# Second layer of a two-layer transformer: the quads at which the feed-forward's steps stand

## The chip, the core and the metric

The kernel runs on one core of one Trainium2 chip. A core has TensorE (PE, matmuls; PEld are its weight loads), VectorE (DVE), ScalarE (ACT), GpSimd (POOL) and SyncE (SP, which here issues DMAs), each with an instruction queue of its own that runs in order, and they wait for each other by semaphores. The metric is the device time of one execution in microseconds (us); less is better.

## The reference

Input x has 16 batches of 512 rows of 128. Each of two layers adds an attention and a feed-forward to it:

```
x = x + _L0_attn_ref(_layernorm(x, axis=-1), ...)   # 16 heads of 8, causal
x = x + _L0_ffn_ref(_layernorm(x, axis=-1), ...)    # 8 experts, the best 2 for each row
x = x + _L1_attn_ref(_layernorm(x, axis=-1), ...)   # 16 heads of 8, no mask
x = x + _L1_ffn_ref(_layernorm(x, axis=-1), ...)    # the part that the change touches
```

The second feed-forward rounds its inputs to a 4-bit grid, in blocks of 16 with a scale each:

```
def fp4_quant_dequant(x):      # per block of 16
    scale = maximum(max(abs(x)) / 6, 1e-12)
    q = GRID[searchsorted(MID, abs(x / scale))] * sign(x) * scale
def fp4_linear(x, w):  return fp4_quant_dequant(x) @ fp4_quant_dequant(w).T
h = silu(fp4_linear(x, w_gate)) * fp4_linear(x, w_up)       # 128 -> 352
return fp4_linear(h, w_down)                                # 352 -> 128
```

## The kernel before

It runs in three stages: the first layer's attention with the choice of experts, the experts, and the second layer (`layer_one`). Only the last one is touched.

`layer_one` goes through quads. A quad is four heads (a group, g) by 128 query rows (t), so a batch has 16 quads and the 16 batches 256 (`QUADS` = 16, `NB` = 16, `TT` = 4, `G` = 4). In slot s, PE does for quad s the matmuls whose row maxima DVE takes (L1581, reduced at L1818), and for quad s - 10 (`F = AHEAD` = 10) the scores that ACT turns into probabilities (L1592, exp at L1727); then it multiplies the probabilities of quad s - 11 with v (L1604). All other work of a batch is laid into slots by tables that give for each step an offset: the step of batch b runs in slot 16b + offset. `MIDDLE` stands between the second and the third exp matmul of a slot, `END` behind its matmuls, and `ACT_WORK`, `DVE_WORK` and `POOL_WORK` behind everything else of their engine's slot, in the order of the list; `SP_WORK` orders the DMAs. Each engine walks through the same slots and writes its own queue from them, so the tables fix the order on each engine, and semaphores alone decide the time.

PSUM is used in two rings. DVE's ring (`s`) has two pairs of banks: a pair that PE fills for a row maximum, for attention's output (`out`) or for `up` comes free when DVE has read it. ACT's ring (`t`) has three banks: `exp`, `gate`, `turn`, `down`, `qk`, `v`, `xnT`, `xqT` and `rowmax` go through them and come free when ACT has read them. For the n-th use of a ring PE waits until the use before it in the same bank has been read.

The steps of one batch's second half, in the order in which they need each other (line of the work; engine):

- `out` (L1637 PE, L1828 and L1833 DVE): attention's output of a group, turned and divided by its sums. The fourth group is in slot F + 18.
- `add_x` (L1483 POOL), `stats4` (L1854, L1858 DVE), `factors4` (L1493 to L1506 POOL), `normalise4` (L1779 ACT): residual and layer norm.
- `xlargest`, `xquotient`, `xraised`, `xlowered` (L219, L225, L231, L236, L253, L259 DVE), with `xsizes` between quotient and raised (L241 ACT) and `xscales`, `xq` (L265, L269 POOL): 4-bit rounding of the norm. The same lines serve h.
- `xqT` (L1644 PE, L1752 ACT), `gate` (L1651 PE, L1756 ACT with its Silu), `up` (L1658 PE, L1839 and L219 DVE): the two wide products.
- `hinverse`, `hquotient`, `hraised`, `hlowered` (DVE), `hsizes` (L241 ACT), `hscales`, `hq` (POOL): rounding of h, 1408 elements in each of 128 partitions.
- `turn` (L1668 PE, L1761 ACT), `down` in two halves (L1678 PE, L1765 ACT), `add_down` (L1520 POOL), `store` (SP).

In the same slots stand the steps that prepare the next batch: `gather`, `combine` (POOL, the experts' rows, L1404 to L1419), `stats` (L1854 DVE), `factors` and `normalise` (L1428 to L1449 POOL), `xnT`, `qk` (L1618 PE, L1739 ACT), `v` (L1623, L1743), `split` (L1457 to L1463 POOL), and for each group `split_max` (L1473 to L1479 POOL) and `rowmax` (L1630 PE, L1748 ACT). They stay where they are. Their places modulo 16 that matter here: `stats` 12, `factors` 13, `normalise` 15, `v` 0, `qk` 7 and 8, `split` 8 and 9, `combine` 10 and 11.

The first lines below are the waits of `sizes` and of `normalise4`; both are instructions of ACT's queue.

```
    def sizes(self, act, base, sized):
        act.wait_ge(self.step, (base + 4))       # the quotient
    ...
            def normalise4(b):
                act.wait_ge(ln4_step, LN * (b + 1))   # the last of factors4
```

Of the kernel before, what the change touches and what calls it, by code (L numbers as in the profile page):

```python
# [31 lines left out]
TT = S // P  # L32
# [3 lines left out]
G = 4  # L36
# [14 lines left out]
QUADS = G * TT  # L51
# [246 lines left out]
class Uses:  # L298
# [32 lines left out]
    def due(self, table, s):  # L331

        found = []
        for kind, k, offset in table:
            b, rest = divmod(s - offset, QUADS)
            if rest == 0 and 0 <= b < self.NB and b in self.only.get(kind, (b,)):
                found.append((kind, b, k))
        return found
# [21 lines left out]
def layer_zero(nc, m, psum, dram, NB):  # L360
# [16 lines left out]
        ("xnT", 0, -18), ("attnT", 0, F + 20), ("x2T", 0, F + 29)]  # L377
    END = [("v", 0, -3), ("qk", 0, -14), ("qk", 1, -13), ("proj", 0, F + 21), ("gate", 0, F + 31), ("rank", 0, F + 36),
           ("count", 0, F + 39)]
    ACT_WORK = [("normalise2", 0, F + 26), ("normalise2", 1, F + 27), ("ratio", 0, F + 34)]  # L380
    DVE_WORK = [("stats", 0, -24), ("stats2", 0, F + 22), ("best", 0, F + 32), ("which", 0, F + 33), ("chosen", 0, F + 34),
                ("find", 0, F + 36), ("before", 0, F + 37), ("shares", 0, F + 38)]
# [7 lines left out]
    FIRST, LAST = -30, QUADS * (NB - 1) + F + 40  # L390
    uses = Uses(NB, MIDDLE, END, RING, FIRST, LAST, F, ONLY, False)
    at, due = uses.at, uses.due
# [4 lines left out]
    with ExitStack() as ctx:  # L397
# [246 lines left out]
        def _(pe):  # L644
# [131 lines left out]
            for s in slots:  # L776
                e, a = uses.exp_quad(s), uses.max_quad(s)
                for j in range(HG):
# [16 lines left out]
                    if a is not None:  # L795
                        scores_for_max(a, j)
                for kind, b, k in due(END, s):
                    if kind == "qk":
# [13 lines left out]
        def _(act):  # L812
# [59 lines left out]
            for s in slots:  # L872
                for j in range(HG):
# [6 lines left out]
                    if uses.exp_quad(s) is not None:  # L880
                        exp(uses.exp_quad(s), j)
                for kind, b, k in due(END, s):
                    if RING[kind] == "t":
                        read(kind, b, k)
                for kind, b, k in due(ACT_WORK, s):
                    if kind == "normalise2":
# [5 lines left out]
        def _(dve):  # L892
# [131 lines left out]
            for s in slots:  # L1024
                for j in range(HG):
# [4 lines left out]
                    if uses.max_quad(s) is not None:  # L1030
                        take_max(uses.max_quad(s), j)
                for kind, b, k in due(END, s):
                    if RING[kind] == "s":
                        read(kind, b, k)
                for kind, b, k in due(DVE_WORK, s):
                    if kind == "stats":
# [245 lines left out]
def layer_one(nc, m, psum, dram, NB, out):  # L1282
# [6 lines left out]
    NC = len(CHUNKS)  # L1289
    LN = 7  # L1290
    F = AHEAD
# [1 line left out]
    RING = {"xnT": "t", "qk": "t", "v": "t", "rowmax": "t", "out": "s",  # L1293
            "xqT": "t", "gate": "t", "up": "s", "turn": "t", "down": "t"}
    MIDDLE = [("rowmax", g, 4 * g + 6) for g in range(G)] + [
        ("xnT", 0, -15), ("xqT", 0, F + 32)] + [("turn", k, F + 44) for k in range(NC)]
    END = [("out", g, F + 4 * g + 6) for g in range(G)] + [("v", 0, 0), ("qk", 0, -9), ("qk", 1, -8)] + [("gate", t, F + 33) for t in range(2)] + [("up", 0, F + 33)] + [
        ("gate", t, F + 33) for t in range(2, TT)] + [("up", 1, F + 33), ("down", 0, F + 45), ("down", 1, F + 53)]
    ACT_WORK = [("normalise4", 0, F + 24), ("xsizes", 0, F + 27), ("hsizes", 0, F + 36)]
    DVE_WORK = [("stats", 0, -20), ("stats4", 0, F + 22), ("xlargest", 0, F + 25), ("xquotient", 0, F + 26),  # L1300
                ("xraised", 0, F + 28), ("xlowered", 0, F + 29), ("hinverse", 0, F + 34), ("hquotient", 0, F + 35),
                ("hraised", 0, F + 37), ("hlowered", 0, F + 38)]
    POOL_WORK = [("split_max", g, 4 * g + 5) for g in range(G)]
    POOL_WORK += [("gather", k, -30 + (0, 1, 3, 4)[k // 2]) for k in range(2 * TT)]
    POOL_WORK += [("combine", 0, -22), ("combine", 1, -21), ("factors", 0, -19), ("normalise", 0, -17),
                  ("split", 0, -8), ("split", 1, -7), ("add_x", 0, F + 21), ("factors4", 0, F + 23),
                  ("xscales", 0, F + 26), ("xq", 0, F + 30), ("hscales", 0, F + 34), ("hq", 0, F + 39), ("add_down", 0, F + 55)]
    SP_WORK = [("max_out", g, 4 * g + 7) for g in range(G)] + [("parts", 0, -6), ("parts", 1, -5)]
    SP_WORK += [("stack", g, (-4, -2, 1, 5)[g]) for g in range(G)] + [("store", 0, F + 56)]
    FIRST, LAST = -30, QUADS * NB + F + 41  # L1310
    uses = Uses(NB, MIDDLE, END, RING, FIRST, LAST, F, {}, True)
    at, due = uses.at, uses.due
    slots = range(FIRST, LAST)

    with ExitStack() as ctx:
# [6 lines left out]
        stats, mean_var, rstd = sb("stats", [P, TT, 6]), sb("mean_var", [P, TT, 2]), sb("rstd", [P, 4, TT])  # L1322
        xn, xnT = sb("xn", [P, TT, E]), sb("xnT", [P, S])
# [8 lines left out]
        stats4, mean_var4, rstd4 = sb("stats4", [P, TT, 6]), sb("mean_var4", [P, TT, 2]), sb("rstd4", [P, 4, TT])  # L1332
        xn4, xq, xqT = sb("xn4", [P, TT * E]), sb("xq", [P, TT * E]), sb("xqT", [P, S])
        h, hq, hqT = sb("h", [P, TT * HID]), sb("hq", [P, TT * HID]), sb("hqT", [P, NC, S])
# [382 lines left out]
        def _(act):  # L1717
# [65 lines left out]
            for s in slots:  # L1783
# [9 lines left out]
                for kind, b, k in due(END, s):  # L1793
                    if RING[kind] == "t":
                        read(kind, b, k)
                for kind, b, k in due(ACT_WORK, s):
                    if kind == "normalise4":
# [7 lines left out]
        def _(dve):  # L1805
# [55 lines left out]
            for s in slots:  # L1861
# [3 lines left out]
                for kind, b, k in due(END, s):  # L1865
                    if RING[kind] == "s":
                        read(kind, b, k)
                for kind, b, k in due(DVE_WORK, s):
                    xb, hb = QUANT_STEPS * b, QUANT_STEPS * b
# [110 lines left out]
```

## Time and profile before

| | us |
|---|---|
| median of 3 runs (lowest, highest) | 2290.62 (2287.9, 2296.34) |
| the profiled execution | 2289.21 |
| its span, first to last instruction | 2287.5 |
| PE busy in it | 1965.4 (86%) |
| DVE busy | 1588.3 (69%) |
| ACT busy | 1395.9 (61%) |
| POOL busy | 1078.2 (47%) |

The profile records one execution: when each instruction began and ended on each engine, and from the semaphores who ended an engine's idle time. Busy shares are means over three stages with different limits, so a change in the second layer is read from stretches of that stage. Ends of matmuls are modelled, and neighbours overlap a little in the record.

### The profile page before, as it was taken

What the parts mean: (1) busy time and instruction counts of PE and PEld (TensorE: products, weight loads), DVE (VectorE), ACT (ScalarE), POOL (GpSimd) and SP (SyncE); (2) the same over time, 40 slices, a digit from 0 to 9 for tenths busy, and PEclk for the clock granted to TensorE, in tenths of its full rate; (3) what the DMA queues carried; (4) which work ended last, traced back from release to release, by engine and by line L of the source; (5) the groups of instructions that cost most, each with busy time, mean ns of one, the idle gap of its engine ahead of it and who ended that gap; (6) DMA issues with size and microseconds to landing.
All of it is one profiled execution on the core that took longest, in us unless ns stands there. A gap on an engine that the chain in (4) does not pass through costs nothing.

```text
span 2287.5 us, 45032 instructions
## 1 busy us (share of the span) xinstructions
PE 1965.4 (86%) x13445; PEld 991.6 (43%) x13603; DVE 1588.3 (69%) x4202; ACT 1395.9 (61%) x3097; POOL 1078.2 (47%) x1777
## 2 busy tenths in 40 slices
PE   2999999999999939999827889899888999998984
PEld 1455455554555419989701223233333333333333
DVE  3888887887878633332127788878888888888844
ACT  0466666666666624444305777777777777777772
POOL 6433646547464250000065555666656656664222
PEclk7899999999999969999958999999999999999997
DMA  5232223222232025544312222222222122221100
GB/s 176 81 96 68 86 76 92 73 73 86 77 92 76 25 68 144 142 135 140 109 57 73 68 61 62 63 61 61 62 64 67 58 62 61 63 59 53 55 6 14
DMA packets 167649, 174.15 MB, mean 76 GB/s; under 512 B 42545, under 2 KB 126193, under 8 KB 167281
## 3 DMA queue, kind: packets, MB, share of 16 engines
q1 hardware_dynamic: 157776, 153.87, 22.7%
q0 software_dynamic: 8192, 16.79, 2.6%
q8 instruction: 112, 1.84, 0.4%
q14 instruction: 129, 1.05, 0.2%
q10 hardware_dynamic: 1440, 0.60, 0.1%
HBM read 120.30 MB, written 49.28 MB: 74 GB/s over the span
## 4 chain that ended last, share of the span: by engine, by line
PE 23%; DVE 15%; issue 5%; ACT 3%; POOL 2%; SPq 1%; DMA 1%; another core or an unknown queue 0%; ACTq 0%; DVEq 0%; POOLq 0%
DVE l_rowmax L1818 9%; PE bank L1604 6%; PE bank L1592 5%; PE pair L1581 3%; PE bank L1678 2%; PE bank L1651 2%; PE pair L1658 2%; DVE l_hq L236 2%; PE bank L1618 1%; DVE l_stats L1854 1%; DVE l_hq L259 1%; ACT l_probs L1727 1%; POOL l_chosen_rows L1404 1%; PE bank L1668 1%; DVE l_h L1839 1%
## 5 line engine op out<-in xcount | busy, mean ns | idle before, releaser
L1818 DVE TENSOR_REDUCE l_rowmax<-pair 128x2 f32<-128x1024 f32 x512 | 596.9, 1215 | 142.9 <-PE pair L1581 142.9
L1727 ACT ACTIVATE l_probs<-bank 128x512 f32<-128x512 f32 x1024 | 554.1, 602 | 94.3 <-PE bank L1592 66.7
L907 DVE CUSTOM_DVE_ANT_0 pair<-pair,mask_rows_q 128x512 f32<-128x512 f32 (+3 forms) x1024 | 475.8, 517 | 96.8 <-PE pair L667 90.3
L823 ACT ACTIVATE l_probs<-bank 128x256 f32<-128x256 f32 (+3 forms) x769 | 307.6, 444 | 106.7 <-PE bank L679 102.9
L667 PE MATMUL pair<-k_stack,q_stack 96*128 96x512 bf16 (+3 forms) x1024 | 314.8, 312 | 25.2 <-DVE l_rowmax L907 14.7
L1592 PE MATMUL bank<-q_stack,k_stack 128*128 128x512 bf16 x930 | 298.9, 388 | 33.1 <-ACT l_probs L1727 12.0
L1604 PE MATMUL bank<-l_probs,v_aug 128*32 128x512 f32 x2048 | 277.8, 614 | 4.2 <-ACT l_oT L1772 2.5
L1581 PE MATMUL pair<-k_stack,q_stack 64*128 64x512 bf16 x1024 | 177.6, 393 | 94.5 <-DVE l_rowmax L1818 64.1
L677 PE MATMUL bank<-q_stack,k_stack 128*128 128x384 bf16 (+3 forms) x720 | 212.8, 299 | 0.2
L691 PE MATMUL bank<-l_probs,v_aug 128*32 128x512 f32 (+3 forms) x2048 | 191.8, 447 | 20.2 <-ACT l_probs L823 17.5
L1592 PEld LDWEIGHTS bank<-q_stack,k_stack 128*128 128x128 bf16 x1024 | 74.9, 97 | 252.1 <-ACT l_probs L1727 136.3
L679 PE MATMUL bank<-mask_rows_k,ident_bf 128*128 128x128 bf16 x769 | 166.6, 219 | 3.9 <-DMA q_stack<-l_rowmaxT 0.5
L667 PEld LDWEIGHTS pair<-k_stack,q_stack 96*128 96x128 bf16 x1024 | 100.2, 98 | 115.7 <-DVE l_rowmax L907 47.4
L1581 PEld LDWEIGHTS pair<-k_stack,q_stack 64*128 64x128 bf16 x1024 | 39.6, 94 | 243.5 <-DVE l_rowmax L1818 138.4
L1404 POOL DMA_INDIRECT l_chosen_rows<-rows_out,l_slot_now x128 | 126.2, 986 | 39.9 <-issue 28.1
L907 DVE DVE_READ_ACCUMULATOR2_ANT l_rowmax<- 128x1 f32 x1024 | 143.1, 140 | 0.0
L616 POOL DMA_INDIRECT rows_in<-l_xn,l_slot x128 | 127.8, 999 | 31.3 <-issue 29.5
L1274 DVE TENSOR_TENSOR experts_y<-bank,b 128x256 f32<-128x256 f32 x72 | 30.4, 422 | 160.3 <-PE bank L1198 160.3
L1198 PEld LDWEIGHTS bank<-w,experts_hT 128*128 128x128 f32 x1152 | 139.1, 192 | 3.9
L1402 POOL COPY l_slot_now<-slots 128x8 int32<-128x8 int32 x16 | 3.0, 186 | 291.8 <-POOLq L1106 291.8
L1198 PE MATMUL bank<-w,experts_hT 128*128 x1152 | 140.1, 275 | 0.0
L823 ACT ACTIVATE l_probs<-pair 128x384 f32<-128x384 f32 (+3 forms) x255 | 113.0, 443 | 38.1 <-PE pair L679 35.2
(286 smaller groups left out, 3370.2 us busy)
## 6 DMA issues: line engine op xcount, KB each, us to landing
q_stack<-scratch SPq DMA_DIRECT2D x192, 96.0 KB
k_stack<-scratch SPq DMA_DIRECT2D x192, 96.0 KB
experts_w<-in_w SPq DMA_DIRECT2D x72, 256.0 KB, 2.5
q_stack<-scratch SPq DMA_DIRECT2D x320, 48.0 KB
k_stack<-scratch SPq DMA_DIRECT2D x320, 48.0 KB
scratch<-l_q_parts SPq DMA_DIRECT2D x32, 384.0 KB, 2.5
scratch<-l_k_parts SPq DMA_DIRECT2D x32, 384.0 KB, 2.6
experts_rows<-rows_in SPq DMA_DIRECT2D x72, 128.0 KB, 2.2
```

What stands on the lines that cost most here:

```text
L667: nc.tensor.matmul(bank[:, 0:keys(t)], q_stack[b % 2][0:MAXROW, h_, t * P:(t + 1) * P], k_stack[b % 2][0:MAXROW, h_, 0:keys(t)], start=Tru ...
L677: nc.tensor.matmul(bank[:, first(t):S], k_stack[b % 2][:, h_, t * P:(t + 1) * P], q_stack[b % 2][:, h_, first(t):S], start=True, stop=False)
L679: nc.tensor.matmul(bank[:, first(t):first(t) + P], ident_bf[:, :], m["mask_rows_k"][:, :], start=False, stop=True).then_inc(t_mm, 1)
L691: last = nc.tensor.matmul(pv_bank[j * VW:(j + 1) * VW, first(t):S], v_aug[b % 2][:, t, g * HG + j, :], probs[:, (a * HG + j) % PSLOTS, fir ...
L823: nc.scalar.activation(probs[:, (a * HG + j) % PSLOTS, c0:S], bank[:, c0:S], ACT.Exp, scale=SCALE).then_inc(t_read, 1)
L907: nc.vector.tensor_tensor_reduce(scores, scores, m["mask_rows_q"][:, S - keys(t):S], 1.0, LOWEST, ALU.add, ALU.max, rowmax[:, g % 2, c:c + ...
L1198: last = nc.tensor.matmul(y_bank[j % 2][:, s * E:(s + 1) * E], hT[j % 2][:, c, s * P:(s + 1) * P], m["w2"][:, e, c, :], start=c == 0, stop ...
L1581: last = nc.tensor.matmul(banks[:, half * S:(half + 1) * S], q_stack[b % 2][rows, h_, t * P:(t + 1) * P], k_stack[b % 2][rows, h_, :], sta ...
L1592: nc.tensor.matmul(bank[:, :], k_stack[b % 2][:, h_, t * P:(t + 1) * P], q_stack[b % 2][:, h_, :], start=True, stop=True).then_inc(t_mm, 1)
L1604: last = nc.tensor.matmul(pv_bank[j * VW:(j + 1) * VW, :], v_aug[b % 2][:, t, g * HG + j, :], probs[:, (a * HG + j) % PSLOTS, :], start=t ...
L1727: nc.scalar.activation(probs[:, (a * HG + j) % PSLOTS, :], bank[:, :], ACT.Exp, scale=SCALE).then_inc(t_read, 1)
L1818: nc.vector.tensor_reduce(largest, banks[:, :].rearrange("p (k n) -> p k n", k=2), X_AXIS, ALU.max).then_inc(s_read, 1)
```

## The change

Six lines of tables in `layer_one` change. The offsets of the feed-forward's steps become smaller, from `add_x` (F + 21 to F + 19) to `store` (F + 56 to F + 40), and the number of slots (`LAST`) becomes 16 less. No step is added, taken away or rewritten.

```diff
--- before.py
+++ after.py
@@ -1293,21 +1293,21 @@
     RING = {"xnT": "t", "qk": "t", "v": "t", "rowmax": "t", "out": "s",
             "xqT": "t", "gate": "t", "up": "s", "turn": "t", "down": "t"}
     MIDDLE = [("rowmax", g, 4 * g + 6) for g in range(G)] + [
-        ("xnT", 0, -15), ("xqT", 0, F + 32)] + [("turn", k, F + 44) for k in range(NC)]
-    END = [("out", g, F + 4 * g + 6) for g in range(G)] + [("v", 0, 0), ("qk", 0, -9), ("qk", 1, -8)] + [("gate", t, F + 33) for t in range(2)] + [("up", 0, F + 33)] + [
-        ("gate", t, F + 33) for t in range(2, TT)] + [("up", 1, F + 33), ("down", 0, F + 45), ("down", 1, F + 53)]
-    ACT_WORK = [("normalise4", 0, F + 24), ("xsizes", 0, F + 27), ("hsizes", 0, F + 36)]
-    DVE_WORK = [("stats", 0, -20), ("stats4", 0, F + 22), ("xlargest", 0, F + 25), ("xquotient", 0, F + 26),
-                ("xraised", 0, F + 28), ("xlowered", 0, F + 29), ("hinverse", 0, F + 34), ("hquotient", 0, F + 35),
-                ("hraised", 0, F + 37), ("hlowered", 0, F + 38)]
+        ("xnT", 0, -15), ("xqT", 0, F + 26)] + [("turn", k, F + 34) for k in range(NC)]
+    END = [("out", g, F + 4 * g + 6) for g in range(G)] + [("v", 0, 0), ("qk", 0, -9), ("qk", 1, -8)] + [("gate", t, F + 27) for t in range(2)] + [("up", 0, F + 27)] + [
+        ("gate", t, F + 27) for t in range(2, TT)] + [("up", 1, F + 27), ("down", 0, F + 35), ("down", 1, F + 37)]
+    ACT_WORK = [("normalise4", 0, F + 21), ("xsizes", 0, F + 22), ("hsizes", 0, F + 29)]
+    DVE_WORK = [("stats", 0, -20), ("stats4", 0, F + 20), ("xlargest", 0, F + 22), ("xquotient", 0, F + 22),
+                ("xraised", 0, F + 23), ("xlowered", 0, F + 23), ("hinverse", 0, F + 28), ("hquotient", 0, F + 29),
+                ("hraised", 0, F + 30), ("hlowered", 0, F + 31)]
     POOL_WORK = [("split_max", g, 4 * g + 5) for g in range(G)]
     POOL_WORK += [("gather", k, -30 + (0, 1, 3, 4)[k // 2]) for k in range(2 * TT)]
     POOL_WORK += [("combine", 0, -22), ("combine", 1, -21), ("factors", 0, -19), ("normalise", 0, -17),
-                  ("split", 0, -8), ("split", 1, -7), ("add_x", 0, F + 21), ("factors4", 0, F + 23),
-                  ("xscales", 0, F + 26), ("xq", 0, F + 30), ("hscales", 0, F + 34), ("hq", 0, F + 39), ("add_down", 0, F + 55)]
+                  ("split", 0, -8), ("split", 1, -7), ("add_x", 0, F + 19), ("factors4", 0, F + 21),
+                  ("xscales", 0, F + 23), ("xq", 0, F + 24), ("hscales", 0, F + 28), ("hq", 0, F + 32), ("add_down", 0, F + 38)]
     SP_WORK = [("max_out", g, 4 * g + 7) for g in range(G)] + [("parts", 0, -6), ("parts", 1, -5)]
-    SP_WORK += [("stack", g, (-4, -2, 1, 5)[g]) for g in range(G)] + [("store", 0, F + 56)]
-    FIRST, LAST = -30, QUADS * NB + F + 41
+    SP_WORK += [("stack", g, (-4, -2, 1, 5)[g]) for g in range(G)] + [("store", 0, F + 40)]
+    FIRST, LAST = -30, QUADS * (NB - 1) + F + 41
     uses = Uses(NB, MIDDLE, END, RING, FIRST, LAST, F, {}, True)
     at, due = uses.at, uses.due
     slots = range(FIRST, LAST)
```

Modulo 16 the steps before and now stand in these slots (F is 10):

| step | before | now |
|---|---|---|
| add_x, stats4, factors4, normalise4 | 15, 0, 1, 2 | 13, 14, 15, 15 |
| xlargest, xquotient, xsizes, xraised, xlowered | 3, 4, 5, 6, 7 | 0, 0, 0, 1, 1 |
| xq, xqT, gate and up | 8, 10, 11 | 2, 4, 5 |
| hinverse, hquotient, hsizes, hraised, hlowered | 12, 13, 14, 15, 0 | 6, 7, 7, 8, 9 |
| hq, turn, down, add_down | 1, 6, 7 and 15, 1 | 10, 12, 13 and 15, 0 |

ACT, from the load of Silu's table on (l_h is h, l_hq its quotient, l_probs the probabilities). Before:

```order
L1756 ACT_TABLE_LOAD
L1756 ACTIVATE l_h<-bank 128x352 x4
L1727 ACT_TABLE_LOAD
L1727 ACTIVATE l_probs<-bank 128x512 x10
L1748 COPY l_rowmaxT<-bank 48x128
L1727 ACTIVATE l_probs<-bank 128x512 x2
L241 ACTIVATE l_h<-l_hq 128x1408
```

Now:

```order
L1756 ACT_TABLE_LOAD
L1756 ACTIVATE l_h<-bank 128x352 x4
L1727 ACT_TABLE_LOAD
L1727 ACTIVATE l_probs<-bank 128x512 x2
L1748 COPY l_rowmaxT<-bank 48x128
L1727 ACTIVATE l_probs<-bank 128x512 x3
L1772 COPY l_oT<-bank 128x512
L1727 ACTIVATE l_probs<-bank 128x512 x3
L1739 ACTIVATE l_q_f<-bank 128x512
L241 ACTIVATE l_h<-l_hq 128x1408
```

Between the gates and hsizes (L241) stood twelve exps, three quads; now there are eight, and a copy of attention's sums and the read of q.

DVE in the same place, behind the reads of up (l_rowmax are the row maxima, two instructions a quad). Before:

```order
L1818 TENSOR_REDUCE l_rowmax<-pair 128x2 x2
L1828 RECIPROCAL l_recip<-pair 128x16
L1833 TENSOR_TENSOR l_attn<-pair,l_recip 128x4x32
L1854 BN_STATS l_stats<-x_res 128x6 x4
L1858 BN_AGGR l_mean_var<-l_stats 128x2 x4
L225 TENSOR_SCALAR l_h_scales<-l_h_scales 128x88
L231 RECIPROCAL l_h_scales<-l_h_scales 128x88
L1818 TENSOR_REDUCE l_rowmax<-pair 128x2 x2
L236 TENSOR_TENSOR l_hq<-l_h,l_h_scales 128x1408
```

Now:

```order
L1818 TENSOR_REDUCE l_rowmax<-pair 128x2 x2
L225 TENSOR_SCALAR l_h_scales<-l_h_scales 128x88
L231 RECIPROCAL l_h_scales<-l_h_scales 128x88
L1818 TENSOR_REDUCE l_rowmax<-pair 128x2 x2
L236 TENSOR_TENSOR l_hq<-l_h,l_h_scales 128x1408
```

The quotient (L236) stands two quads behind up in both; attention's read and the next batch's stats no longer lie between.

POOL, from the last of `factors` to the first of `factors4` (L1446 and L1449 normalise, L1483 add_x, L1473 to L1479 split_max). Before:

```order
L1439 TENSOR_TENSOR l_rstd<-l_rstd 128x4
L1446 TENSOR_TENSOR l_xn<-x_res,l_rstd 128x512
L1449 TENSOR_TENSOR l_xn<-l_xn,l_rstd 128x512
L1483 TENSOR_TENSOR x_res<-x_res,l_attn 128x512
L1473 CAST l_rowmax_parts<-l_rowmax 128x16
L1475 TENSOR_TENSOR l_rowmax_rest<-l_rowmax,l_rowmax_parts 128x16
L1477 CAST l_rowmax_parts<-l_rowmax_rest 128x16
L1479 TENSOR_TENSOR l_rowmax_parts<-l_rowmax_rest,l_rowmax_parts 128x16
L1493 TENSOR_SCALAR l_rstd<-l_mean_var 128x4
```

Now:

```order
L1439 TENSOR_TENSOR l_rstd<-l_rstd 128x4
L1483 TENSOR_TENSOR x_res<-x_res,l_attn 128x512
L1446 TENSOR_TENSOR l_xn<-x_res,l_rstd 128x512
L1449 TENSOR_TENSOR l_xn<-l_xn,l_rstd 128x512
L1493 TENSOR_SCALAR l_rstd<-l_mean_var 128x4
```

add_x went ahead of normalise, and factors4 follows normalise directly, ahead of the split of the last group's maxima.

## Rows read from the trace of the kernel before

**Rows 1.** Windows: length, busy us by engine (PE, PEld, DVE, ACT, POOL), granted clock, DMA share, GB/s.
```profile
1748.23:1812.90 64.67, 58.37 (x344) 20.94 (x348) 53.90 (x72) 48.98 (x96) 40.71 (x60) 1.00 0.21 63
...
1800.00:2000.00 200.00, 179.38 (x1042) 63.74 (x1058) 165.05 (x224) 149.34 (x287) 123.65 (x183) 0.99 0.21 62
...
1873.81:1877.22 3.41, 3.41 (x14) 1.09 (x13) 3.24 (x3) 1.13 (x3) 1.55 (x2) 0.50 0.03 4
```

**Rows 2.** Waits, 1500 to 2150 us: waiter <- waited for, us in total, times, longest.
```profile
PE pair L1581 <- DVE l_rowmax L1818: 41.5, 60, 0.9
```

**Rows 3.** Timeline of PE: start, us, line, operation, out<-in, count [idle before <-releaser].
```profile
1776.28 1.50 PE L1678 MATMUL bank<-w_down_T,l_hqT 128*128 128x128 f32 x12
...
1781.57 0.59 PE L1592 MATMUL bank<-q_stack,k_stack 128*128 128x512 bf16 x2
...
1784.23 0.60 PE L1592 MATMUL bank<-q_stack,k_stack 128*128 128x512 bf16 x2
...
1798.93 0.38 PE L1592 MATMUL bank<-q_stack,k_stack 128*128 128x512 bf16 x1
...
1808.96 0.61 PE L1592 MATMUL bank<-q_stack,k_stack 128*128 128x512 bf16 x2
...
1812.16 0.38 PE L1592 MATMUL bank<-q_stack,k_stack 128*128 128x512 bf16 x1
...
1873.63 0.90 PE L1592 MATMUL bank<-q_stack,k_stack 128*128 128x512 bf16 x2
...
1878.41 0.38 PE L1592 MATMUL bank<-q_stack,k_stack 128*128 128x512 bf16 x1
...
2208.51 0.61 PE L1592 MATMUL bank<-q_stack,k_stack 128*128 128x512 bf16 x1 [2.39 <-ACT l_probs L1727]
```

**Rows 4.** Timeline of ACT, one batch and the end.
```profile
1776.48 0.60 ACT L1739 ACTIVATE l_q_f<-bank 128x512 f32<-128x512 f32 x1 [0.82 <-PE bank L1618]
...
1800.53 1.09 ACT L1727 ACTIVATE l_probs<-bank 128x512 f32<-128x512 f32 x2 [0.31 <-PE bank L1592]
...
1806.35 1.38 ACT L241 ACTIVATE l_h<-l_hq 128x1408 f32<-128x1408 f32 x1 [0.35 <-DVE l_hq L236]
...
2206.33 1.65 ACT L1779 ACTIVATE l_xn<-x_res,l_rstd 128x128 f32<-128x128 f32 x4 [1.29 <-POOL l_rstd L1506]
...
2254.61 0.63 ACT L241 ACTIVATE l_xn<-l_xq 128x512 f32<-128x512 f32 x1 [2.68 <-DVE l_xq L236]
```

**Rows 5.** Timeline of DVE, one batch and the end.
```profile
1799.15 0.24 DVE L1828 RECIPROCAL l_recip<-pair 128x16 f32<-128x16 f32 x1
...
1800.54 0.38 DVE L1858 BATCH_NORM_AGGREGATE l_mean_var<-l_stats 128x2 f32<-128x6 f32 x4
...
1803.86 2.46 DVE L236 TENSOR_TENSOR l_hq<-l_h,l_h_scales 128x1408 f32<-128x1408 f32 x1
...
2238.38 0.29 DVE L1833 TENSOR_TENSOR l_attn<-pair,l_recip 128x128 f32<-128x128 f32 x1
...
2244.70 0.86 DVE L1854 BATCH_NORM_STATS2 l_stats<-x_res 128x6 f32<-128x128 f32 x4
```

**Rows 6.** Timeline of POOL, an early batch and a steady one.
```profile
1296.37 0.19 POOL L1493 TENSOR_SCALAR l_rstd<-l_mean_var 128x4 f32<-128x4 f32 x1 [3.36 <-DVE l_mean_var L1858]
...
1752.42 1.48 POOL L1493 TENSOR_SCALAR l_rstd<-l_mean_var 128x4 f32<-128x4 f32 x1 [3.80 <-DVE l_mean_var L1858]
...
1756.56 2.59 POOL L269 TENSOR_TENSOR l_hq<-l_hq,l_h_scales 128x1408 f32<-128x1408 f32 x1
...
1803.80 1.04 POOL L1446 TENSOR_TENSOR l_xn<-x_res,l_rstd 128x512 f32<-128x512 f32 x1
...
1807.18 1.26 POOL L1483 TENSOR_TENSOR x_res<-x_res,l_attn 128x512 f32<-128x512 f32 x1
```

**Rows 7.** Instructions of a line or tile: count, ns min/median/max, first and last start.
```profile
L1449 POOL TENSOR_TENSOR l_xn<-l_xn,l_rstd x16: 1038/2300/2303, 1159.6 to 2066.4; 128x512 f32<-128x512 f32 x16
...
L236 DVE TENSOR_TENSOR l_hq<-l_h,l_h_scales x16: 1615/2450/2456, 1349.5 to 2267.4; 128x1408 f32<-128x1408 f32 x16
```

## Prediction

> **What bounds the kernel now.** I read first the page's 40 slices: the second layer fills about the second half of them, evenly until the last two, in which DVE's share and the clock drop; there no row maximum is left to take. I call these the steady part and the end. Then the busy times of one batch of the steady part, from its first row maximum to that of the next batch [rows 1]: 64.67 us, in which PE is busy 58.37, DVE 53.90, ACT 48.98 and POOL 40.71. PE carries the period and stands idle for 64.67 - 58.37 = 6.30 us of it. Then who ends that idle time: over the ten batches between 1500 and 2150 us PE's row-maximum matmuls waited 41.5 us for DVE to empty a pair of PSUM banks [rows 2], so 4.15 us a batch. The reader is to see that DVE, less busy than PE on the whole, gets more than a quad's worth of extra work in some quads, and PE waits there. A quad with nothing extra takes PE 2.66 us, from 1781.57 to 1784.23 [rows 3]. Last, the order on ACT, DVE and POOL round the feed-forward, since these are in-order queues: an instruction that waits holds everything behind it. I count quads modulo 16, so quad 12 of a batch is the one in which its group 3 comes out.
>
> **What the change moves.** No instruction is added or removed. The work of the feed-forward is spread otherwise over the quads, and three of its handovers lose slack. The absolute value of the h quotient (hsizes, ACT) stood one quad behind the quotient (hquotient, DVE) and now stands in the same quad; the same for xsizes and xquotient; and normalise4 (ACT) now stands in the same quad as factors4 (POOL). In each, ACT waits at its own queue's head with the next quad's exps behind it, and PE, whose ring has three banks, can run three uses ahead and then waits for ACT. The trace of before shows such a case once: near the end, where quads are short, ACT waited 1.29 us for factors4 before normalise4 and spent 1.65 us on it [rows 4], and PE stood still for 2.39 us [rows 3]. So PE's idle time is about ACT's wait plus its operation less 0.55 us. I price the steps for one batch, as idle time of PE.
>
> **normalise4.** The chain starts where DVE ends stats in quad 12, at 1800.54 + 0.38 = 1800.92 [rows 5], 2.0 us after PE began quad 13 (1798.93) [rows 3]. POOL then has factors, 2.88 us (to 1803.80), add_x 1.26, normalise and factors4 [rows 6]. Normalise takes 2 x 1.04 = 2.1 us alone, but 3.4 us in the steady part, where its second half has a median of 2.30 [rows 6, 7]. Factors4 takes 4.14 us (1752.42 to 1756.56), of which the first operation is 1.48; the same operation took 0.19 at 1296.37 [rows 6]. The long forms stand where DVE runs a pass of the h quantiser beside them, the short ones where it does not; behind the change no such pass stands beside these two. So the chain is 2.88 + 1.26 + 2.1 + 2.85 = 9.1 us by the short forms and 11.7 by the long. ACT gets to normalise4 after quads 13, 14 and 15: three plain quads, two halves of down at 1.6 each (quad 15 has 3.20 us from its third exp to the next quad, 1808.96 to 1812.16 [rows 3], and I estimate that 1.6 of them, some six tenths of a plain quad, would be there without down), and 0.2 for a transposition, 11.4 in all; less the 2.0, plus 0.4 for a copy, is 9.8. Wait 0 or 1.9, idle time of PE 1.1 or 3.0. I take **1.5**, near the short forms.
>
> The Trainium skill says why there are two durations (SBUF — State Buffer, Who interferes with whom): a DVE instruction with two SBUF inputs and a GpSimd instruction that reads SBUF exclude each other, and the one that started first keeps the port to its end. The trace agrees: 2.30 against 1.04 us and 1.48 against 0.19. By that rule the short forms hold here; without it I would have to put in 3.0.
>
> **xsizes.** The nearest row is in the end again: with DVE free, ACT waited 2.68 us between normalise4 and xsizes [rows 4]. Now ACT fills some of this with four exps and a copy of v, while DVE has first to read the next batch's attention output. Between 0 and 2.7; I take **1.5**.
>
> **hsizes.** In before the quotient ended at 1803.86 + 2.46 = 1806.32 [rows 5], in quad 13 of DVE's order, and ACT had ended the exps of its quad 13 at 1800.53 + 1.09 = 1801.62 [rows 4]. Had sizes stood in that quad, ACT would have waited 4.7 us. Of this go: attention's read and stats, which no longer lie between (1799.15 to 1800.92, 1.77 [rows 5]); 0.83, since the quotient takes 1.62 at best where it has no POOL work beside it (median 2.45 [rows 7]); and some 1.4, since ACT now reads q ahead of sizes, which ends 0.8 us after PE's projection (1776.28 to 1777.08 [rows 3, 4]), and PE has a transposition more in these quads. That leaves a wait of 0.7 to 1.1, and sizes itself takes 1.38 [rows 4]. PE gets here earlier than in the row of the end, so the idle time is 2.0 to 2.6, and 3.4 with the long quotient. I take **2.3**.
>
> **What DVE still holds up.** Its passes over h come in quads 6 to 9 now, one each, 0.9 to 1.6 us over a plain quad where PE has 0.4 to spare. They are further from attention's read and stats than before, so I put less than the 4.15 of [rows 2]: between 1.0 and 4.15, taken at **2.3**. **turn** (PE, quad 12) waits for hq (POOL, quad 10, 2.59 us [rows 6]), which stands behind split and combine and may come late: 0 to 2.6, taken at **1.0**. Small gaps: **0.6**.
>
> Sum: 1.5 + 1.5 + 2.3 + 2.3 + 1.0 + 0.6 = 9.2 against 6.30 now, **+2.9 us a batch**. Not all ends can come together; I use +0.9 to +5. Moved at no cost: hscales, xscales, add_down and store, whose engines (POOL, SP) have idle time around them. SP's store is issued when add_down is done; behind it in that queue stands max_out of the next group, one quad later.
>
> **Clock.** A longer wait of PE has a second price. In before PE got half its clock, 0.50, from 1873.81 to 1877.22 [rows 1], behind a stretch with several waits for DVE; from the third exp of that quad 15 to the next quad it took 1873.63 to 1878.41, 4.78 us, against 3.20 in another batch [rows 3]: 1.58 a fall. The wait of 2.39 near the end had PE's next matmuls slow as well. Falls are rare now (the mean from 1800 to 2000 us is 0.99 [rows 1], which is that one fall); with a wait of over 2 us in every batch I put one a batch, 0 to 2.
>
> **The whole.** Fourteen batches have their feed-forward inside the steady part: 14 x 2.9 = 41, and 14 x 1.58 less some 2 that before pays already = 20. At the end, stats4 of the last batch stands behind the h passes of the batch before: it began at 2244.70, 6.0 us after attention's last write (2238.38 + 0.29) [rows 5]. Behind the change these passes are done by then, -6 + 1.4 for add_x, so about -5. The rest of the last batch's chain is as long as before: being 16 quads sooner over saves nothing there, since empty quads take no time. Against it one more turn and down falls into the steady part, 4.8 us, of which 3 come back behind it: +2. Sum: +41 + 20 - 3 = +58 on the profiled execution's 2289.21 (its span of 2287.50 and 1.7 around it; the median of the runs, 2290.62, is 1.4 higher): **2347 us**.
>
> **Rivals.** (1) *Faster: DVE's bunching was all there was.* If the quotient ends before ACT has read q, hsizes waits for nothing, and PE's 4.15 shrinks to 1.0: the batch gains some 1.6, 14 x 1.6 + 3 = 25, **2264 us**. It decides at a quotient that ends at most 0.8 us after PE begins quad 8; my working has 1.4 to 1.9. For it: DVE's work is spread more evenly. Against it: the 4.7 us above. Chance 0.09. (2) *Waits change places*: hsizes costs 2, xsizes and turn nothing: **2290 us**, 0.11. (3) *POOL is late*: the long forms at normalise4 (3.0) and all of turn's 2.6: 3.1 us a batch more, **2390 us**, 0.12; the 1.48 and 2.30 of [rows 6, 7] speak for it, the places of the h passes against it. (4) *The clock falls twice a batch*, at hsizes and at normalise4 or turn: +22, **2369 us**, 0.15. (5) *It hardly falls*, -20, **2327 us**, 0.15: the waits are split by matmuls. My forecast has the other 0.38.
>
> A rule of the Trainium skill stands behind (4): matmul bursts cut up by waits fall back to the slow clock at each wait and pay the return every time (TensorE: Matmul & The Clock Gate, HAM oscillation — how this bites in real kernels). The trace shows one such fall in full, and steady batches with waits of under 0.9 us that mostly keep the clock.
>
> **Range and chances.** What a measurement of this kernel tells from no change is about 0.5%, 11 us. Slower by more: 0.38 + 0.12 + 0.15 + 0.15 = 0.80; within: 0.11; faster: 0.09. The range runs from rival (2) to rival (3): 2290 to 2390.
>
> **What would show it.** Right: in the timeline of ACT a gap before hsizes and xsizes ended by DVE's quotient, each followed by a gap of PE ended by ACT's exp; the list of waits with ACT's exps over DVE's row maxima; a period of 67 to 70 us; a granted clock of one half more often. Wrong: a period under 64.7, no gap before L241, or a gap of PE ended by a DMA or by rowmax's transposition, which I have at no cost.

## The result, and the profile after

The changed kernel takes 2329.05 us (median of 8 runs, 2323.78 to 2332.24), the kernel before beside it 2294.69 (8 runs): ratio 1.0149, 95% interval 1.0131 to 1.0167, so slower by about 34 us. The profiled execution of the changed kernel took 2335.28, six more than its median, and that of before 2289.21, five and a half less than the 2294.69. The accounts below are made on the two profiles, so about 12 of their 46 us lie between executions of the same kernel.

| us | before | after | difference | forecast |
|---|---|---|---|---|
| start to the first row maximum of the second layer | 1191.3 | 1195.4 | +4.1 | 0 |
| batches 0 and 1 | 100.9 | 102.0 | +1.1 | 0 |
| batches 2 to 15, to the last row maximum | 901.5 | 937.4 | +35.9 | +61 |
| the end, from there to the end of the span | 93.8 | 98.8 | +5.0 | -3 |
| outside the span | 1.7 | 1.7 | 0 | 0 |
| profiled execution | 2289.2 | 2335.3 | +46.1 | +58 |

The first row lies ahead of the change and differs between executions of other kernels too (1189.8 to 1195.5 below). Batches are cut at their first row maximum, as in [rows 1]; "the last row maximum" is where DVE starts on the last quad's. In after a batch comes in two lengths: 66.18 us where the clock holds, and 67.1 to 67.9 where it falls to half once. The windows of after, columns as in [rows 1], show one batch without a fall, the 200 us of [rows 1], and a fall:

```profile
1635.60:1701.78 66.18, 58.91 (x344) 21.08 (x348) 53.62 (x71) 48.84 (x96) 39.84 (x60) 1.00 0.21 58
1800.00:2000.00 200.00, 176.09 (x1019) 64.05 (x1036) 160.35 (x211) 145.02 (x280) 116.96 (x177) 0.98 0.21 61
1605.77:1609.18 3.41, 3.41 (x12) 1.55 (x8) 2.08 (x3) 0.64 (x3) 1.18 (x5) 0.50 0.37 120
```

PE's idle time rose from 6.30 to 7.27 us and its busy time by 0.54, although the times of its matmuls in the two batches add up to nearly the same (154.0 and 154.2): in the record neighbours overlap less. The other engines do the same work. The lists of waits, 1500 to 2150 us, show whom PE waits for now. The first line is of before, the others of after:

```profile
PE bank L1592 <- ACT l_probs L1727: 6.3, 11, 0.6
```

```profile
PE bank L1592 <- ACT l_probs L1727: 50.2, 33, 2.2
...
PE pair L1581 <- DVE l_rowmax L1818: 12.4, 28, 0.9
```

The wait for DVE of [rows 2] shrank from 41.5 to 12.4 us, and ACT took its place with 50.2 for 6.3. PE's timeline of one batch says where. These are its waits of the batch from 1635.60 on, all but one of 0.16:

```profile
1637.32 0.39 PE L1592 MATMUL bank<-q_stack,k_stack 128*128 128x512 bf16 x1 [1.22 <-ACT l_probs L1727]
...
1643.11 0.88 PE L1592 MATMUL bank<-q_stack,k_stack 128*128 128x512 bf16 x2 [1.36 <-ACT l_probs L1727]
...
1662.70 0.39 PE L1581 MATMUL pair<-k_stack,q_stack 64*128 64x512 bf16 x2 [0.23 <-DVE l_h L1839]
...
1665.88 0.39 PE L1581 MATMUL pair<-k_stack,q_stack 64*128 64x512 bf16 x2 [0.15 <-DVE l_rowmax L1818]
...
1672.36 0.39 PE L1592 MATMUL bank<-q_stack,k_stack 128*128 128x512 bf16 x1 [2.21 <-ACT l_probs L1727]
...
1678.80 0.39 PE L1581 MATMUL pair<-k_stack,q_stack 64*128 64x512 bf16 x2 [0.19 <-DVE l_rowmax L1818]
...
1681.75 0.39 PE L1581 MATMUL pair<-k_stack,q_stack 64*128 64x512 bf16 x2 [0.32 <-DVE l_rowmax L1818]
...
1682.88 0.39 PE L1581 MATMUL pair<-k_stack,q_stack 64*128 64x512 bf16 x2 [0.74 <-DVE l_rowmax L1818]
...
1686.03 1.53 PE L1668 MATMUL bank<-ident,l_hq 128*128 128x128 f32 x12 [0.15 <-POOL l_hq L269]
```

On ACT the same three places are normalise4, xsizes and hsizes; the last two stand at the head of its queue and wait for DVE's quotient. The first does not wait; PE waits there for the operation itself:

```profile
1635.14 1.65 ACT L1779 ACTIVATE l_xn<-x_res,l_rstd 128x128 f32<-128x128 f32 x4
...
1641.94 0.63 ACT L241 ACTIVATE l_xn<-l_xq 128x512 f32<-128x512 f32 x1 [1.13 <-DVE l_xq L236]
...
1670.44 1.38 ACT L241 ACTIVATE l_h<-l_hq 128x1408 f32<-128x1408 f32 x1 [0.94 <-DVE l_hq L236]
```

And POOL has the short forms at normalise and factors4, to be held against the 2.30 of [rows 7] and the 1.48 of [rows 6]:

```profile
1696.74 1.04 POOL L1449 TENSOR_TENSOR l_xn<-l_xn,l_rstd 128x512 f32<-128x512 f32 x1
...
1698.40 0.19 POOL L1493 TENSOR_SCALAR l_rstd<-l_mean_var 128x4 f32<-128x4 f32 x1 [0.62 <-DVE l_mean_var L1858]
```

**The end** went the other way than forecast. PE's timeline of after there:

```profile
2246.98 0.39 PE L1592 MATMUL bank<-q_stack,k_stack 128*128 128x512 bf16 x1 [2.66 <-ACT l_probs L1727]
...
2281.52 2.78 PE L1668 MATMUL bank<-ident,l_hq 128*128 128x128 f32 x12 [3.16 <-POOL l_hq L269]
2284.10 1.06 PE L1637 MATMUL pair<-ident,l_oT 128*128 128x128 f32 x4
...
2300.49 2.71 PE L1651 MATMUL bank<-w_in_T,l_xqT 128*128 128x352 f32 x4 [0.68 <-ACT l_xqT L1752]
...
2323.53 5.49 PE L1678 MATMUL bank<-w_down_T,l_hqT 128*128 128x128 f32 x24 [0.67 <-ACT l_hqT L1761]
```

The first line is the wait behind xsizes. With no row maxima left the quads are short, and turn of batch 14 (L1668) stands on PE ahead of the last `out` (L1637), which waits behind it. From the last row maximum to attention's last write it is 51.0 us, in before 45.0 (2193.66 to 2238.67). The gain that was forecast is there: stats4 began 1.5 us after that write where it had taken 6.0 [rows 5]. But gate and down of the last batch ran at half clock, in 2.71 and 5.49 us (1.45 and 2.94 in before). From that write to the end of the span it is 47.8 us, 1.0 less than before.

### The profile page after: what moved, and what is told of

The parts are those of the page before. It is cut to its first block, busy times and chain, and to the rows that moved or that the text cites. A ratio compares the mean times of both kernels' runs of the same rounds, so it can differ in the third digit from the quotient of the medians.

```text
span 2333.6 us, 45027 instructions
## 1 busy us (share of the span) xinstructions
PE 1990.6 (85%) x13438; PEld 1007.4 (43%) x13603; DVE 1586.7 (68%) x4202; ACT 1397.2 (60%) x3099; POOL 1055.3 (45%) x1777
## 3 DMA queue, kind: packets, MB, share of 16 engines
q14 instruction: 128, 1.05, 0.1%
## 4 chain that ended last, share of the span: by engine, by line
PE 23%; DVE 10%; POOL 8%; issue 5%; ACT 3%; SPq 1%; DMA 0%; ACTq 0%; another core or an unknown queue 0%; DVEq 0%; POOLq 0%
PE bank L1604 7%; PE bank L1592 5%; DVE l_rowmax L1818 5%; PE pair L1581 3%; PE bank L1651 2%; PE pair L1637 2%; ACT l_probs L1727 2%; PE pair L1658 2%; POOL l_hq L269 1%; SPq L78 1%; PE bank L1678 1%; POOL l_chosen_rows L1413 1%; ACT l_xn L1779 1%; PE bank L1618 1%; DVE l_hq L236 1%
## 5 line engine op out<-in xcount | busy, mean ns | idle before, releaser
L1592 PE MATMUL bank<-q_stack,k_stack 128*128 128x512 bf16 x923 | 304.6, 391 | 96.7 <-ACT l_probs L1727 78.8
L1592 PEld LDWEIGHTS bank<-q_stack,k_stack 128*128 128x128 bf16 x1024 | 80.4, 98 | 321.4 <-ACT l_probs L1727 222.7
L691 PE MATMUL bank<-l_probs,v_aug 128*32 128x512 f32 (+3 forms) x2048 | 192.5, 448 | 20.1 <-ACT l_probs L823 17.5
```

The costliest lines, as they stand in the source:

```text
L691: last = nc.tensor.matmul(pv_bank[j * VW:(j + 1) * VW, first(t):S], v_aug[b % 2][:, t, g * HG + j, :], probs[:, (a * HG + j) % PSLOTS, fir ...
L1592: nc.tensor.matmul(bank[:, :], k_stack[b % 2][:, h_, t * P:(t + 1) * P], q_stack[b % 2][:, h_, :], start=True, stop=True).then_inc(t_mm, 1)
```

## Theories

**Mine:** the three waits that lost slack set the period, hsizes above all, and the clock falls behind them. **Rival 1:** something else sits right behind hsizes (DVE's passes over h, held up by POOL), so that giving hsizes its quad back moves the wait and gains nothing. **Rival 2:** what the change lost is lost at places that I put at little, turn and the end.

In the names of the kernels, h is "hsizes a quad later", x is "xsizes a quad later", c is "combine two batches' halves four quads sooner"; b_ starts from the kernel before, all others from the changed one. Lines of the tables not shown are as in the kernel that they start from.

## Experiment: the kernel before with hsizes one quad sooner (b_hsizes)

```diff
-("hsizes", 0, F + 36)
+("hsizes", 0, F + 35)
```

> The kernel before, with hsizes alone moved from F + 36 to F + 35, into the quad of hquotient. Theory: ACT waits up to 4.7 us there, PE some 5 us less the 3.0 us that it waits for DVE in these quads anyway; a batch gains 2 to 4 us of length, and the clock falls in more of them: the whole is 30 to 65 us slower than before. Rival (DVE sets the pace in these quads and ACT's wait is hidden behind it): under 10 us slower.

Measured: 2346.22 us (2341.79 to 2347.47), ratio 1.024 (1.0218 to 1.0262). This one step alone costs more than the whole change. ACT waits 4.74 us for the quotient, PE 3.71, and in every batch from 3 to 13 the clock falls there; a batch takes 68.3 us. ACT, PE and the first half of the fall, which lasts 6.83 us here and begins while PE still waits:

```profile
1835.27 1.38 ACT L241 ACTIVATE l_h<-l_hq 128x1408 f32<-128x1408 f32 x1 [4.74 <-DVE l_hq L236]
```

```profile
1837.19 1.09 PE L1592 MATMUL bank<-q_stack,k_stack 128*128 128x512 bf16 x2 [3.71 <-ACT l_probs L1727]
```

```profile
1833.97:1837.38 3.41, 0.19 (x1) 0.10 (x1) 3.41 (x3) 2.11 (x3) 3.39 (x2) 0.50 0.31 106
```

So lost slack at one handover is enough, and the prediction's reading of what the wait would be in the old place (4.7 us) was right. In the changed kernel the wait is 0.94: the prediction put the difference down to work that moved out of the way.

## Experiments: hsizes, xsizes and both one quad later (h_later, x_later, hx_later)

```diff
 h_later
-("turn", k, F + 34)   ("down", 0, F + 35)   ("hsizes", 0, F + 29)
+("turn", k, F + 35)   ("down", 0, F + 36)   ("hsizes", 0, F + 30)
-("hraised", 0, F + 30), ("hlowered", 0, F + 31)   ("hq", 0, F + 32)
+("hraised", 0, F + 31), ("hlowered", 0, F + 32)   ("hq", 0, F + 33)
 x_later
-("xsizes", 0, F + 22)   ("xraised", 0, F + 23), ("xlowered", 0, F + 23)   ("xq", 0, F + 24)
+("xsizes", 0, F + 23)   ("xraised", 0, F + 24), ("xlowered", 0, F + 24)   ("xq", 0, F + 25)
```

> The changed kernel, with the part of the h chain behind its quotient one quad later: hsizes F + 30, hraised F + 31, hlowered F + 32, hq F + 33, turn F + 35, first half of down F + 36. Theory (ACT's waits in the quotient's quad are the price): PE's 2.21 us of idle time behind hsizes goes, and with it most falls of the clock; a steady batch takes 63.5 to 64.7 us and the whole 2285 to 2303 us, 25 to 45 under the changed kernel. The end also gets some 3 us shorter, since turn of the last batch but one no longer stands ahead of the last batch's attention output on PE. Rival (the h passes on neighbouring quads hold PE up through DVE, wherever hsizes stands): DVE's waits take over, a batch stays at 65.5 to 66.2 us and the whole gains under 10 us.

> The changed kernel, with xsizes, xraised, xlowered and xq one quad later (F + 23, F + 24, F + 24, F + 25), all else as changed. Theory: the 1.36 us that PE idles behind xsizes go, 0.8 to 1.4 us a batch, and the 2.7 us at the start of the end too; the whole gains 12 to 25 us against the changed kernel. Rival (that idle time only stands where PE would else wait for DVE): under 6 us.

> Both shifts together. Theory: the two prices are apart and add up; a batch takes 62.5 to 63.7 us and the whole 2265 to 2290 us, so it would beat the kernel before as well, by up to 1.2%: the more even spread of DVE's work is worth that much once ACT does not wait. Rival (the spread is worth nothing, the changed kernel lost only because waits were added): back to the time of before within 0.5%, with DVE's waits of PE as long as before, some 4 us a batch.

| kernel | median us (range) | ratio to before | batch without a fall |
|---|---|---|---|
| after | 2329.05 (2323.78 to 2332.24) | 1.0149 | 66.18 |
| h_later | 2323.2 (2321.16 to 2328.5) | 1.0142 | 66.2 |
| x_later | 2311.52 (2310.47 to 2315.26) | 1.0092 | 65.13 |
| hx_later | 2300.7 (2298.76 to 2301.62) | 1.0048 | 65.17 |

x_later does what my theory says: the wait of 1.36 is gone, and the batch is 1.05 shorter. h_later does not: its batch is as long as the changed kernel's and the whole gains under 10 us, as its rival and rival 1 say. hsizes waits for nothing there (1742.03 on ACT, no idle time before it), quad 8 is shorter by 2.4 us, but quad 10 grew from 2.27 to 5.06. DVE's timeline of h_later in quads 9 and 10, and POOL's beside it:

```profile
1744.57 2.16 DVE L253 SCALAR_TENSOR_TENSOR l_hq<-l_h,l_hq 128x1408 f32<-128x1408 f32 x1
...
1748.92 2.87 DVE L259 SCALAR_TENSOR_TENSOR l_hq<-l_h,l_hq 128x1408 f32<-128x1408 f32 x1
```

```profile
1748.41 1.90 POOL L1413 TENSOR_TENSOR l_chosen_rows<-l_chosen_rows,shares 128x1024 f32<-128x1024 f32 x1
1750.39 2.52 POOL L1416 TENSOR_TENSOR l_chosen_rows<-l_chosen_rows 128x512 f32<-128x512 f32 x1
```

Alone, hlowered (L259) takes 1.6 us. Here it began while combine's L1413 ran, and ended 1.5 us after that instruction (1750.31 to 1751.79), as if it had started then; combine's next, 1.27 alone, took 2.52 in turn. PE pays for it:

```profile
1753.07 0.39 PE L1581 MATMUL pair<-k_stack,q_stack 64*128 64x512 bf16 x2 [1.56 <-DVE l_rowmax L1818]
1754.11 0.39 PE L1581 MATMUL pair<-k_stack,q_stack 64*128 64x512 bf16 x2 [0.65 <-DVE l_rowmax L1818]
```

A rule of the Trainium skill fits this, the one that the prediction drew on for POOL (SBUF — State Buffer, Who interferes with whom): two-input DVE instructions and GpSimd instructions that read SBUF exclude each other until the first has ended. The rows agree in both directions, 2.87 against 1.6 and 2.52 against 1.27.

hx_later misses its theory of 62.5 to 63.7 us a batch; its time is that of its rival, within 0.5% of before. It gains more than x_later for other reasons, as its batch is no shorter. Between the two profiles 2.1 us of the gain lie in batches 3 to 13, where the clock fell three times for x_later's five (seven in the changed kernel), 9.1 in batches 14 and 15 and behind them, where turn stands a quad later and the clock fell in neither of the two, and the rest lie ahead of batch 3.

## Experiments: combine out of the way (hc, hxc, b_combine)

```diff
-("combine", 0, -22), ("combine", 1, -21)
+("combine", 0, -26), ("combine", 1, -25)
```

> The kernel of h_later, with the next batch's combine four quads sooner (offsets -26 and -25 for -22 and -21), into quads 6 and 7, where POOL stood idle 6.6 and 5.3 us. In h_later hraised and hlowered took 2.16 and 2.87 us for 1.61 and 1.59 alone, and PE then waited 1.56 and 0.65 for DVE. Theory (the passes lose that time to POOL's combine and split, which read SBUF beside them): hlowered falls to 1.6 to 2.2, PE's two waits to under 1.0 together, a batch to 64.2 to 65.2 us without falls of the clock, the whole to 2290 to 2308. Rival (three h passes on quads 8 to 10 are too much for DVE wherever POOL works): a batch stays over 65.7, the whole over 2313.

> The kernel of hx_later, with the same move of combine. Theory: as in hc and beside the gain of xsizes, 63.2 to 64.2 us a batch, the whole 2270 to 2290, so faster than the kernel before by up to 0.8%. Rival: over 2296, as hx_later.

> The kernel before, with the same move of combine alone. No pass over h stands beside combine there (they are in quads 13, 15 and 0), so by the theory nothing changes: within 8 us. If POOL's lateness as such cost time, it would gain 10 us or more; if POOL's new work in quads 6 and 7 met xlowered or split, it would lose as much.

Measured: hc (h_later with this) 2316.74 us, ratio 1.0105 (1.0083 to 1.0127); hxc (hx_later with this) 2300.96, 1.0032 (1.0019 to 1.0045); b_combine (the kernel before with this) 2310.75, 1.0081 (1.0059 to 1.0103). DVE's timeline of hc:

```profile
1666.71 1.25 DVE L225 TENSOR_SCALAR l_h_scales<-l_h_scales 128x88 f32<-128x88 f32 x1
...
1670.82 1.82 DVE L236 TENSOR_TENSOR l_hq<-l_h,l_h_scales 128x1408 f32<-128x1408 f32 x1
...
1678.48 1.61 DVE L253 SCALAR_TENSOR_TENSOR l_hq<-l_h,l_hq 128x1408 f32<-128x1408 f32 x1
...
1682.42 1.61 DVE L259 SCALAR_TENSOR_TENSOR l_hq<-l_h,l_hq 128x1408 f32<-128x1408 f32 x1
```

Both passes are back at 1.61, so it was combine and split that held them up: quad 10 fell from 5.06 to 3.81. That is still 1.5 over the changed kernel's 2.27, though no pass is held up there any more. So the theory has the passes right and the time wrong: by its batch of 65.82 and its time hc lies at its rival, three passes in quads 8 to 10 being too much for DVE. hxc misses its theory as well, with 64.77 us a batch for 63.2 to 64.2. But combine, now in quads 6 and 7, meets the small hinverse instruction (L225, 1.25 us where the changed kernel has 0.20), and these two quads grew from 6.8 to 8.1. The batch gained only 0.4 and lost its falls.

b_combine is my miss: I expected it within 8 us of the kernel before, and it is 17 slower. Its steady batches gained nothing (65.0 to 65.7 in most, against 64.67): in ten of batches 3 to 13 PE waited 0.2 to 1.4 us in quad 10 for POOL's split_max, which stands behind split and so behind combine. The end is 4.1 longer than that of before, with the last down at half clock. And the second layer starts later: its first row maximum is at 1204.0, behind a wait of PE for the first keys of 31.21 us (24.31 in before). The first rows are PE's first row-maximum matmul in b_combine, the second POOL's timeline ahead of it:

```profile
1203.30 1.03 PE L1581 MATMUL pair<-k_stack,q_stack 64*128 64x512 bf16 x4 [31.21 <-DMA k_stack<-scratch]
```

```profile
1165.83 1.04 POOL L1449 TENSOR_TENSOR l_xn<-l_xn,l_rstd 128x512 f32<-128x512 f32 x1
...
1178.78 1.89 POOL L1413 TENSOR_TENSOR l_chosen_rows<-l_chosen_rows,shares 128x1024 f32<-128x1024 f32 x1 [1.64 <-DMA l_chosen_rows<-rows_out,l_slot_now]
...
1183.32 0.62 POOL L1457 TENSOR_SCALAR l_q_parts<-l_q_f 128x512 bf16<-128x512 f32 x1
```

The second batch's combine (L1413) now stands ahead of the first batch's split (L1457), from which the first keys come. From normalise to split it takes 17.5 us here and 11.3 in before (1159.63 to 1170.95), where combine came behind split. These are 6.2 of the 12.7 us; the other half lies ahead of this normalise, whose start differs among the other kernels too (its second half from 1158.4 to 1164.2 without this edit). All three kernels with this edit start at 1203.1 to 1204.0, all others at 1189.8 to 1195.5, so hc and hxc carry this loss too.

## Experiment: the quotient sooner (xq_early)

x_later with hquotient directly behind hinverse, so that hsizes keeps its quad and no longer waits:

```diff
-("hinverse", 0, F + 28), ("hquotient", 0, F + 29)
+("hinverse", 0, F + 28), ("hquotient", 0, F + 28)
```

> The kernel of x_later, with hquotient one quad sooner (F + 28, behind hinverse), so that the quotient is ready when ACT comes to hsizes and the passes after it stand as in the changed kernel. Theory: of PE's 2.21 us behind hsizes the part for ACT's wait goes and about 1.2 stay for the operation itself; PE waits for DVE some 0.5 more in quads 6 and 7; the clock falls in fewer batches; 64.2 to 65.0 us a batch and 2285 to 2302 us in all. Rival (DVE's waits take it all, as in h_later): over 2307.

Measured: 2293.73 us (2290.66 to 2298.1, 10 runs), ratio 1.0005 (0.9989 to 1.0021), equal to before. Nothing is left of the loss. Quads 6, 7 and 8 went from 3.11, 3.73 and 6.07 to 4.84, 2.27 and 4.76, the batch to 64.50, and the clock fell in none of batches 3 to 13. My theory holds here for two of its three waits: with x's wait, hsizes' wait and the falls behind it gone the loss is gone, as long as DVE's last two passes stay clear of combine. The third, normalise4, is still there with 1.23 us a batch, and no run takes it away. From 1500 to 2150 us it comes to 12.3, less than PE's waits for DVE's row maxima have shrunk, from 41.5 in before [rows 2] to 24.0.

## Experiments: turn (a_turn, xqt, xqth)

In the batches of xq_early PE still waits 0.84 us for hq. a_turn is the changed kernel with the edit below alone, xqt is xq_early with it, xqth is xqt with hq ahead of combine on POOL.

```diff
-("turn", k, F + 34)   ("down", 0, F + 35), ("down", 1, F + 37)
+("turn", k, F + 35)   ("down", 0, F + 36), ("down", 1, F + 37)
```

> The changed kernel with turn one quad later (F + 35, quad 13) and the first half of down with it (F + 36, quad 14). Theory (the last batches' extra 5 to 6 us come from turn of batch 14 standing on PE ahead of the last out, where it waits 3.16 us for hq and takes 2.78): the last out comes 6 us sooner, the end (last row maximum to the end of the span) goes from 98.8 to 93 or less; in the steady part PE's wait for hq of 0.15 goes and nothing else changes, 66.0 to 66.3 us a batch without a fall of the clock: 2320 to 2325 us. Rival (the end is longer because ACT waits 4.36 us for xsizes there and the clock falls): the end stays within 2 us of 98.8, 2326 to 2331 us.

> The kernel with xsizes a quad later and hquotient a quad sooner, with turn one quad later as well. Theory: PE's 0.84 us for hq go in each of 13 batches (11 us), and the last out comes 6 us sooner: 2272 to 2281 us, faster than the kernel before. Rival 1 (POOL is late with hq by more than a quad, or turn in quad 13 meets other work): the gap stays before L1668 or another takes its place, 2284 to 2296 us. Rival 2 (only the end gains): 2285 to 2289 us.

> The same with hq ahead of combine in POOL's queue. Theory: with turn in quad 13 nobody waits for hq any more, so its 1.9 us sooner are worth nothing, and combine, 2.6 us later, is still in time for stats in quad 12: within 5 us of the kernel without this. Rival (combine's second half comes late for stats): PE waits for DVE in quads 12 and 13, more than 8 us slower than that.

| kernel | median us (range) | ratio to before | batch without a fall | the end |
|---|---|---|---|---|
| a_turn | 2321.55 (2320.45 to 2325.12) | 1.0115 (1.0095 to 1.0135) | 65.93 | 97.2 |
| xqt | 2280.59 (2277.83 to 2288.93) | 0.9938 (0.9919 to 0.9957) | 63.54 | 90.1 |
| xqth | 2281.52 (2277.93 to 2283.3) | 0.9934 (0.9918 to 0.9949) | 63.63 | 90.3 |

xqt beats the kernel before by 0.6%; a batch is 1.1 us shorter than before. xqth is the same: hq earlier is worth nothing once nobody waits for it.

Rival 2 has a small part: by the medians a_turn is 7.5 us below the changed kernel. Between the profiles the batches are 9.4 us shorter in all, 0.25 in each by the waits, the rest since the clock fell in five instead of seven of batches 3 to 13. In a_turn the last `out` does come sooner: from the last row maximum to attention's last write it is 46.1 us, 5 less than in after, as my theory said. The end as a whole gained only 1.6, where I had 6. Two timelines of a_turn, PE's and ACT's, show who took the rest:

```profile
2271.76 5.41 PE L1678 MATMUL bank<-w_down_T,l_hqT 128*128 128x128 f32 x24 [0.67 <-ACT l_hqT L1761]
```

```profile
2277.20 0.37 ACT L1765 COPY l_result<-bank 128x256 f32<-128x256 f32 x1 [2.11 <-PE bank L1678]
2277.47 1.65 ACT L1779 ACTIVATE l_xn<-x_res,l_rstd 128x128 f32<-128x128 f32 x4
```

Down of batch 14 ran at half clock, and normalise4 of the last batch stands behind its reads on ACT; POOL had the last of factors4 ready at 2274.76. In xqt that down took 2.94 us, and its end is 3.7 shorter than that of before.

## Why the prediction was right, and where it missed

It said slower, 2347 us in a range of 2290 to 2390; measured were 2329.05 at the median and 2335.28 in the profile. By its steps, in us of PE's idle time a batch, from the batch without a fall:

| step | predicted | measured |
|---|---|---|
| normalise4 | 1.5 (1.1 to 3.0) | 1.22 |
| xsizes | 1.5 (0 to 2.7) | 1.36 |
| hsizes | 2.3 (2.0 to 3.4) | 2.21 |
| what DVE still holds up | 2.3 (1.0 to 4.15) | 1.63 |
| turn | 1.0 (0 to 2.6) | 0.15 |
| small gaps | 0.6 | 0.70 |
| sum | 9.2 | 7.27 |

The total came nearer than its parts: the steady part was put 25 us too high, the end 8 too low, and what comes ahead of batch 2 rose by 5, where I had nothing. That these partly cancel is luck. Against the 58 forecast the profiles have 46 and the medians 34.

**The three handovers** were right in kind and size. ACT's wait for hsizes was 0.94 against 0.7 to 1.1 worked out. The rule "idle time is ACT's wait plus its operation less 0.55", taken from one row of the end, gives 1.10, 1.21 and 1.77 with the waits measured here, against 1.22, 1.36 and 2.21; in b_hsizes it gives 5.57 against 3.71, so it isn't good for long waits.

**DVE and turn** were the terms too large: 0.7 and 0.85 over. The passes over h met POOL less than I feared, and hq came in time, since hlowered ended early enough. With idle time up by 0.97 instead of 2.9, the period rose by 1.51, 0.54 of it in busy time of PE as the record has it, which I had not put in at all.

**The clock** was mis-sized. I put one fall a batch at 1.58, and 20 us net. In batches 3 to 13 after fell seven times, at 1.0 to 1.7 each, 9.5 us in all over 66.18 a batch; in the same batches before fell twice, 3.2 us. So that is 0.6 us a batch net against the 20 / 14 = 1.4 of mine, nearer to rival (5), which I gave 0.15.

**The end** failed: -3 predicted, +5.0 measured. "One more turn and down falls into the steady part, +2" took them as busy time. I had not asked what stands behind turn on PE in short quads: the last out, held up by turn's wait and its slow matmuls. And the last batch's own gates and down, "as long as before", ran longer at half clock. The -5 for stats4 was right (-4.6).

The Trainium skill's rule on matmul bursts cut up by waits (TensorE: Matmul & The Clock Gate, HAM oscillation — how this bites in real kernels) has the clock fall back at each wait and the return paid for every time; its example has waits for DMAs, longer than any wait of PE in the changed kernel's steady part. b_hsizes agrees, with a fall at every wait of 3.71. The changed kernel shows falls behind a shorter wait, but not behind each: the same wait of 2.21 was there in every one of batches 3 to 13, and the clock fell in seven of the eleven, each time 0.3 to 1.6 us behind its end. Why in these and not in the others is not settled.

## What to carry to other kernels

In a pipeline of in-order queues a step that stands in the same slot as its producer is not sooner, it is a wait at the head of the consumer's queue; price it as that wait plus the operation, less what the rings let the others run ahead. Before giving it a slot back, look at what the steps behind it will then lie beside: h_later paid its whole gain back where DVE's passes met POOL and each other, and moving the producer forward (xq_early) was the better way. A schedule written as one table for all batches needs a look of its own at the first and the last batch, where a step that is hidden elsewhere can hold up the path.

## What the runs showed of the hardware

- A DVE pass of 1408 elements with two inputs took 1.61 us alone, and 2.16 or 2.87 where POOL was in a two-input instruction as it started; POOL's 1.27 became 2.52 behind such a pass. Even DVE's TENSOR_SCALAR over 88 elements took 1.25 instead of 0.20 beside combine (hc), and ended 0.05 us behind its instruction.
- A fall of PE's clock to half for 3.41 us in the steady part cost 1.0 to 1.7 us here, and came without a long stop: in after just behind the wait of 2.21 (ended 1604.46, fall from 1605.77); in h_later, where no wait is over 1.6 in these batches, in eight of batches 3 to 13, within 1.1 us behind waits of 1.56 and 0.65; in hx_later, with the same two waits, in three.
